# Attention on one core: in each slot the maximum unit's matmul stands ahead of the score's matmul

**Trace summary.** How to read it: one execution, slowest core, us unless ns; L and a number is a source line. 1 busy time by engine, 2 the same in 40 slices (tenths; PEclk the granted TensorE clock), 3 DMA queues, 4 the chain that set the end, 5 groups by cost and what they waited for, 6 DMA issues and landing times. The chain is left out here.

```text
span 4711.9 us, 75190 instructions
## 1 busy us (share of the span) xinstructions
PE 4000.2 (85%) x18884; PEld 1770.0 (38%) x18884; DVE 3285.4 (70%) x6558; ACT 2421.8 (51%) x4532; POOL 3452.9 (73%) x1737
## 2 busy tenths in 40 slices
PE   1999999999999999999489979688878888878887
PEld 0233223332333233232088644344434444434443
DVE  5777677676767677677122642588888888888887
ACT  0466566666656666666322543244444444444444
POOL 1499899898989989899633220477777777778776
PEclk9899999999999999999799989899999999999999
DMA  5111111111111111110287878699999999999998
GB/s 177 48 50 44 44 55 44 43 52 55 49 45 44 55 41 44 53 55 30 116 340 291 304 256 203 248 384 384 380 368 354 377 374 369 373 374 362 378 388 328
DMA packets 301218, 939.83 MB, mean 199 GB/s; under 512 B 40737, under 2 KB 74145, under 8 KB 290513
## 3 DMA queue, kind: packets, MB, share of 16 engines
q0 software_dynamic: 165888, 604.05, 33.4%
q1 hardware_dynamic: 133840, 330.43, 20.9%
q10 hardware_dynamic: 1152, 1.57, 0.1%
HBM read 780.62 MB, written 104.43 MB: 188 GB/s over the span
## 5 line engine op out<-in xcount | busy, mean ns | idle before, releaser
L1380 POOL DMA_INDIRECT gat<-gather_table,idc x1152 | 1348.1, 1170 | 549.4 <-issue 469.1
L568 DVE TENSOR_REDUCE nmx<-mring 128x1 f32<-128x512 f32 x2048 | 1273.8, 677 | 548.2 <-PE mring L677 548.1
L516 ACT ACTIVATE pr<-ering 128x512 f32<-128x512 f32 x2048 | 1136.3, 601 | 788.9 <-PE ering L697 779.0
L396 POOL TENSOR_TENSOR psum<-psum,pr 128x2048 f32<-128x2048 f32 x256 | 1158.2, 4524 | 55.0 <-POOL psum L396 29.7
L1496 PE MATMUL pac<-smt,wds 128*128 128x512 f32 x2304 | 1099.8, 623 | 25.7 <-ACT smt L1395 25.6
L697 PE MATMUL ering<-qs,ks 98*128 98x512 f16 x2048 | 780.3, 390 | 111.2 <-ACT pr L516 58.9
L677 PE MATMUL mring<-ks,qs 96*128 96x512 f16 x2048 | 782.2, 390 | 38.4 <-DVE nmx L568 26.6
L1395 ACT COPY smt<-ptr 128x512 f32<-128x512 f32 x576 | 335.6, 583 | 793.9 <-PE ptr L1508 792.6
L1448 DVE SCALAR_TENSOR_TENSOR pbb<-gat,wtc,pa 128x256 f32<-128x256 f32 x1152 | 514.6, 480 | 265.4 <-ACT pa L1405 251.5
L1508 PE MATMUL ptr<-cst,sm 128*128 128x128 f32 x2304 | 373.2, 288 | 325.4 <-DVE sm L1462 324.8
L396 POOL TENSOR_TENSOR psum<-pr 128x2048 f32<-128x2048 f32 x128 | 579.8, 4530 | 73.9 <-ACT pr L516 73.9
(11 more groups left out here) (126 smaller groups left out, 2809.0 us busy)
## 6 DMA issues: line engine op xcount, KB each, us to landing
toep<-toe SPq DMA_DIRECT2D x32, 2048.0 KB, 7.6
gather_table<-pix SPq DMA_DIRECT2D x64, 512.0 KB, 8.2
va<-v_pixel_major SPq DMA_DIRECT2D x40, 512.0 KB, 13.9
gat<-gather_table,idc POOLq DMA_INDIRECT x1152, 6.4
xs<-xa SPq DMA_DIRECT2D x16, 1024.0 KB, 4.7
xin<-xa SPq DMA_DIRECT2D x16, 1024.0 KB, 5.7
v_pixel_major<-vt SPq DMA_DIRECT2D x32, 512.0 KB, 3.3
attn_out<-yo SPq DMA_DIRECT2D x64, 256.0 KB, 2.4
```

The costliest lines, as they stand in the source:

```text
L396: gp.tensor_tensor(total, part[0] if x == 1 else total, part[x], ALU.add).then_inc(s_add, 1)
L516: act.activation(pr[:, step % NT, n % HQ, :], ering[n % 2][:, :], ACT.Exp).then_inc(s_e, 1)
L568: dve.tensor_reduce(nmx[:, g, n // CH, n % CH:n % CH + 1], mring[n % 3][:, :], AX.X, ALU.max, negate=True).then_inc(s_mf, 1)
L1380: gp.indirect_dma_start(gat[:, r, :, :].rearrange("p q c -> p (q c)"), None, tab, bass.IndirectOffsetOnAxis(ap=idc[:, e, u:u + 1], axis=0) ...
```

**Old kernel.**

| | before |
|---|---|
| median of 3 | 4721.01 us |
| profiled execution | 4713.68 us, span 4711.9 us |
| PE busy | 4000.2 us (85%) |
| DVE busy | 3285.4 us (70%) |
| ACT busy | 2421.8 us (51%) |
| POOL busy | 3452.9 us (73%) |

**Computes.**

```python
# 4 images x 4 areas = 16 areas of 1024 pixels, 8 heads of 32 channels
attn = jnp.einsum('bhdn,bhdm->bhnm', q, k) * scale
attn = jax.nn.softmax(attn, axis=-1)
out = jnp.einsum('bhdm,bhnm->bhdn', v, attn)
...
x = x + layer0(_gn(x))
x = x + layer1(_gn(x))
```

**Change tried.**

`pair(x)` is called with 0 and 1 in each slot; it puts out one score and one maximum unit. Their order is exchanged. With `pair(1)` followed by a q/k projection in some slots and by the weighing in odd ones, the maximum unit now opens each pair and the score closes it. A third unit of a slot, where there is one, stays at the slot's end. No other engine's program is changed.

```diff
                                 def pair(x):
-                                    scores(i, odd, g, slot * 2 + x)
                                     if x < len(units):
                                         max_unit(i + g, odd if g == 0 else 1 - odd, 1 - g, units[x])
+                                    scores(i, odd, g, slot * 2 + x)
```

**Forecast.** The prediction took PE to set the pace in attention, with holds by ACT and DVE priced at nothing. Only the q/k projection chain added time: 4721 + 8 = 4729 us, range 4702 to 4758 us.

**Outcome.** New time over old: 1.0075, so slower.

The kernel took 4757.19 us, median of 5 runs (4744.2 to 4762.22), against 4721.01 us before: ratio 1.0075, 95% interval 1.0059 to 1.009. It is slower by about 36 us. The granted TensorE clock is 0.956 over the profiled execution of either kernel.

The account below looks back on a forecast made before the run.

Parts of the forecast that it names:

- PE is the busiest engine, and the change adds no work: Attention: PE sets the pace without a gap between q/k projections, 4.78 us per two slots; no instruction added or removed.
- the loop through the q/k projections: Projection, score, exponential, two ACT evacuations, next projection: 4.78 to 5.00 us, 9.9 us at most, counted as about 8 us.
- Around a chain that one engine holds, the swap mostly cancels: Attention stretches where ACT's exponentials or DVE's reductions and reciprocals hold PE: the swap priced at nothing.
- both holds: PE held by ACT's exponentials: same two maxima, both behind the weighing; by DVE: 0.22 us lost returns. Each priced at nothing.
- the sizes taken for the holds: PE's idle time over 1,900 us of attention, called small: 45.4 us for ACT's exponentials, 21.1 us for DVE's maxima.
- The way to a faster kernel: Maxima reach DVE earlier; most of 21.1 us and part of 45.4 us go: 4701 us; faster by over 0.2%: 0.23.

**Why the prediction had the direction and missed the size.**

The forecast was 4729 us, slower by 8; the measured time is 4757 us, slower by 36, at the upper edge of the range of 4702 to 4758.

**The main cause.** An area has two groups of 32 slots; a slot's length is the time from its first exponential's start to that of the next slot's, and what is said of slots are medians over the middle 14 areas. PE takes its matmuls in the program's order, and at several places in each area one of them waits for DVE or ACT. With the maximum unit ahead, a score no longer goes out during the wait but behind it, and where PE's work leads back to the engine that holds it, that is up to one matmul, 0.22 us, on every round. In all an area became 2.6 us longer, 39 us in 15 areas. The largest such loop is around the v matmuls in slots 2 to 8 of group 0: v matmuls, evacuation by DVE, a reduction, the held maximum unit, weighing, next v matmuls. Up to the held unit a round takes 3.43 us in both orders; from there to the next v matmuls it took 1.77 us and now takes 1.98, because the score that went out during the wait now stands behind the unit. The round went from 5.20 to 5.41 us, and the stretch it shapes, slots 2 to 11, grew by 1.16 of the 2.6 us that an area lost. With DVE's evacuation of v moved behind its reductions, so that the weighing and no longer the maximum unit waits for it, the same swap changed this stretch by -0.28 us per area, and the attention by 11.5 us in place of 40.5 (the kernel took 4743.67 against 4729.44 us). The rest of the loss is in the places listed below.

**Right: PE is the busiest engine, and the change adds no work.** PE was busy for 2007.1 of 2142.4 us of attention before and for 2019.4 of 2182.9 us after, with the same number of instructions. But it does not go without a gap throughout: at the places below a loop over another engine sets the pace.

**Right in kind, somewhat too large: the loop through the q/k projections.** The forecast let a maximum unit between a projection and the score behind it lengthen the chain over ACT's two evacuations by 0.22 us in three gaps, about 8 us. Slots 12 and 16 grew by 0.21 and 0.15 us, 0.36 us x 15 = 5.4 us. They grew by as much (0.22 and 0.15 us) with the first pair of each slot alone swapped, which puts the maximum unit between projection and score, and by nothing with the second pair alone. A round in the timeline of the kernel after, its second half:

```profile
1021.99 0.38 PE L697 MATMUL ering<-qs,ks 98*128 98x512 f16 x1
...
1024.04 0.79 ACT L480 ACTIVATE qkh<-wbank,bsh,bsc 128x512 f16<-128x512 f32 x1
...
1024.88 0.30 PEld L651 LDWEIGHTS wbank<-xn,wqk 128*128 128x128 f32 x2 [0.39 <-ACT qkh L480]
...
1026.92 0.38 PE L697 MATMUL ering<-qs,ks 98*128 98x512 f16 x1
```

From score to score it is 4.93 us, where it was 4.78 before and the forecast had 5.00; the weight load now waits 0.39 us for the evacuation, where it waited 0.16. The forecast called the chain one without slack. From the score to the end of the second evacuation it takes 2.84 us in both kernels, but the projection then started 0.22 us behind that end (1008.23 to 1008.45) and now starts 0.05 us behind it (1024.83 to 1024.88): 0.17 us of slack. From the projection's start to the next matmul it takes 1.82 us where it took 1.72. So the chain grew by 0.22 - 0.17 + 0.10 = 0.15 us. The middle gap did not grow; there PE also forms denominators (1.04 us), which gives the evacuation time, as read from the order.

**Wrong: "Around a chain that one engine holds, the swap mostly cancels", with both holds priced at nothing.** This step hid about 34 us, 2.25 us per area x 15. It argued that 0.22 us lost on leaving a stretch held by DVE comes back on entering it, and that from the last score of a slot pair over the weighing to the next score the same two maximum units stand as before. The first holds at best where a stretch is held without a break. It does not for a loop, which pays on every round, and at other places the loss comes with nothing in return. The places were:

- The v loop, slots 3, 5 and 7 of group 0: 0.64 us per area, as told under the main cause.
- Slot 9 of group 0: 0.51 us. The evacuation of v and a reduction behind it hold the maximum unit of the second pair here too (with the evacuation moved, the slot grew by 0.04 us); the score behind it left 0.99 us after the one before it (1005.70 to 1006.69) and not 0.43 (989.74 to 990.17 in the kernel before), and ACT then put its two normalisations (1007.60) behind it. In the timeline of the kernel after:

```profile
1005.70 0.38 PE L697 MATMUL ering<-qs,ks 98*128 98x512 f16 x1
...
1006.46 0.39 PE L677 MATMUL mring<-ks,qs 96*128 96x512 f16 x1 [0.38 <-DVE nmx L568]
1006.69 0.38 PE L697 MATMUL ering<-qs,ks 98*128 98x512 f16 x1
```

- Slot 19 of both groups: 0.43 us. The weighing there waits for ACT's copy of the accumulated output: it starts 0.15 us behind the copy's end in both kernels (1014.45 to 1014.60, and 1031.21 to 1031.36). Before, the second pair's maximum unit (1014.26) filled the time between the last score and the weighing; now it goes out ahead of the score (1030.53), PE waits, and the weighing comes as long behind the score as before (0.56 and 0.57 us). Behind the weighing stand two maximum units and not one ahead of the next score, 1.44 us and not 1.23. So the same two units are there, as the forecast had it, but one of them was free. Before and after:

```profile
1014.04 0.39 PE L697 MATMUL ering<-qs,ks 98*128 98x512 f16 x1
1014.26 0.38 PE L677 MATMUL mring<-ks,qs 96*128 96x512 f16 x1
1014.60 1.06 PE L709 MATMUL acc<-pr,vt 128*32 128x512 f32 x8
...
1015.83 0.38 PE L697 MATMUL ering<-qs,ks 98*128 98x512 f16 x1
```

```profile
1030.53 0.38 PE L677 MATMUL mring<-ks,qs 96*128 96x512 f16 x1
...
1030.79 0.39 PE L697 MATMUL ering<-qs,ks 98*128 98x512 f16 x1
...
1031.36 1.07 PE L709 MATMUL acc<-pr,vt 128*32 128x512 f32 x8 [0.17 <-ACT num L490]
1032.36 0.60 PE L677 MATMUL mring<-ks,qs 96*128 96x512 f16 x2
...
1032.80 0.38 PE L697 MATMUL ering<-qs,ks 98*128 98x512 f16 x1
```

- Slot 31 of both groups: 0.44 us. Slots 26 to 31 have no maximum units and ACT sets their pace; the next group's first score now has one ahead of it (it starts 1.22 us behind the weighing, where it was 0.99). That the slot grows by 0.22 us each time is measured, and it does so with the first pair alone swapped too, and not with the second pair alone, as slot 19 does; that nothing gives it back at slot 25, where DVE holds PE, is read from the slots (1.88 and 2.82 us in slots 23 and 25, before and after alike).
- Group 1, slots 8 to 13: 0.36 us, where reciprocals fill DVE. With reductions of 424 in place of 680 ns the swap cost 0.00 us there.
- Slot 29 of group 1 gave back 0.14 us; the cause is open.

**Wrong too: the sizes taken for the holds.** The 21.1 us that PE stood idle for DVE looked too small to matter. It counts idle time behind a matmul's modelled end, and how long a wait lasts does not say what stands in its loop. With DVE's reductions shortened to half the columns that wait was 1.3 us, and the v loop lost as much as ever, 0.65 us per area.

**The way to a faster kernel did not come.** The forecast's strongest argument for 4701 us was that the maximum units reach DVE earlier and PE's waits go away. Between 300 and 2200 us the wait for ACT fell by 10.0 us, but the wait for DVE rose from 21.1 to 47.7 us: a maximum unit that comes earlier comes to a buffer that DVE has not yet released, and the score waits with it.

The Trainium skill, "PSUM — Partial Sum Buffer", section "Engine vs sequencer instructions", says that matmuls start and complete in program order, while a weight load can overlap matmuls in flight. The trace agrees on the order: the score at 989.80 us and the weighing at 990.12 follow the maximum unit held until 989.58, although neither needs its result.

Not settled: the attention's growth and that of the medians differ by 3 to 8 us in either direction over the five pairs of kernels that were measured. The rest of the program varies by some 20 us between profiles of kernels with the same code there (2561 to 2583 us), and the last area by 9 us. Why they vary was not tried. The causes in slots 19 and 31 are read from the trace; that the pairs were swapped one at a time shows that the first pair makes the loss there, and no more.

**What to carry to other kernels.**

In an engine's in-order stream, place each instruction by what it waits for: work that is ready belongs ahead of the one that is held, and the held one last before the work that needs it. To price a swap of two equal instructions, follow each loop that crosses engines and count what stands between the held instruction and the next release. Where such a loop sets the pace, an instruction that moves inside costs up to its full length on every round, even where the wait is short: 0.21 us in the loop through v, 0.15 us in a projection gap that had slack. The idle time of a group does not show such loops, while the distance between the same instruction of successive rounds does.

**What was not expected of the hardware.**

The swap of two matmuls of 0.22 us had effects so regular that single slots could be read: over the middle 14 areas slot 9 of group 0 took 2.38 us before and 2.89 us after, within 0.03 us each time. Against that, the time outside the attention spread over 2561 to 2583 us in eight profiles, more than most effects looked for here.
